# Operand loads of self-attention: from GpSimd's DMA queue to the sync engine's, between ring writes and ring reads

### What does this kernel compute?

```python
r = _sin_rpe(Lq, D, w.dtype)                       # 2*Lq-1 positions
q = (w @ Wq.T).reshape(B, Lq, H, d_head).transpose(0, 2, 1, 3)
k = (w @ Wk.T).reshape(B, Lq, H, d_head).transpose(0, 2, 1, 3)
v = (w @ Wv.T).reshape(B, Lq, H, d_head).transpose(0, 2, 1, 3)
rp = (r @ Wr.T).reshape(2 * Lq - 1, H, d_head).transpose(1, 0, 2)
AC = jnp.einsum('bhid,bhjd->bhij', q + u_bias[None, :, None, :], k)
BD = jnp.einsum('bhid,hjd->bhij', q + v_bias[None, :, None, :], rp)
BD = _rel_shift(BD)                                # row i is moved by its own number of columns
attn = jax.nn.softmax((AC + BD) * scale, axis=-1)
out = jnp.einsum('bhij,bhjd->bhid', attn, v)
```

### Which lines change?

The loads leave GpSimd's program and stand in the sync engine's, behind the ring write of a slot and ahead of the ring read. One load is issued in a slot: queries of the next combination in slot 0 of the current one, its content queries in slot 1, its keys in slots 2 and 3, and in slot 4 (and 6, in one case) a piece of the next head's position rows, which come in four pieces of 1024 columns (two of 128 KB, two of 64 KB) instead of two of 2048 columns (256 and 128 KB). GpSimd keeps the two casts.

```diff
+                pool.wait_ge(s_pad, 2)
+                repeat_queries(0)
+                repeat_content_queries(0)
+                for m in range(NH):
+                    if m + 1 < NH:
+                        repeat_queries(m + 1)
+                    if m >= 1:
+                        repeat_content_queries(m)
+
+            @block.sync
+            def _(sp):
+                sp.dma_start(sel[:, :], d["sel"]).then_inc(s_sel, 16)
+
                 def load(dst, row, parts, m, s):
                     h, b = m // B, m % B
-                    pool.dma_start(dst[row:row + parts.shape[0] * DH, m % 2, 0:L].bitcast(fp32),
+                    sp.dma_start(dst[row:row + parts.shape[0] * DH, m % 2, 0:L].bitcast(fp32),
                                    parts[:, h * DH:(h + 1) * DH, b * L:(b + 1) * L]).then_inc(s, 16)
...
-                def load_positions(h, g):
-                    if g == 0:
-                        rows = rsplit[0:1, h * DH:(h + 1) * DH, :].to_broadcast([2, DH, RW])
+                def load_positions(h, piece):
+                    low, cols = piece // 2, slice(piece % 2 * L, piece % 2 * L + L)
+                    if low:
+                        rows = rsplit[1:2, h * DH:(h + 1) * DH, cols]
                     else:
-                        rows = rsplit[1:2, h * DH:(h + 1) * DH, :]
-                    pool.dma_start(rp[2 * g * DH:(2 + g) * DH, h % 2, :].bitcast(fp32), rows).then_inc(s_rp, 16)
+                        rows = rsplit[0:1, h * DH:(h + 1) * DH, cols].to_broadcast([2, DH, L])
+                    sp.dma_start(rp[2 * low * DH:(2 + low) * DH, h % 2, cols].bitcast(fp32), rows).then_inc(s_rp, 16)
...
+                def load_ahead(s):
+                    m, h, b, k = place_of(s)
+                    if k == 0:
+                        if m + 1 < NH:
+                            sp.wait_ge(s_u, m * TPB + 1)
+                            load_queries(m + 1)
+                    elif k == 1:
+                        if m >= 1:
+                            sp.wait_ge(s_ac, (m - 1) * TPB + 1)
+                            load_content_queries(m)
+                    elif k <= 3:
+                        if m >= 1:
+                            load_keys(m, k - 2)
+                    elif k == 4 or (k == 6 and b == 2):
+                        if b < 3 and h + 1 < H:
+                            load_positions(h + 1, b if k == 4 else 3)
+
                 load_queries(0)
+                for piece in range(4):
+                    load_positions(0, piece)
                 load_content_queries(0)
...
-                for m in range(NH):
-                    h, b = m // B, m % B
-                    pool.wait_ge(s_u, m * TPB + 1)
-                    if m + 1 < NH:
-                        load_queries(m + 1)
-                    if m >= 1:
-                        pool.wait_ge(s_u, m * TPB + 2)
-                        pool.wait_ge(s_ac, (m - 1) * TPB + 1)
-                        load_content_queries(m)
-                        for g in range(2):
-                            pool.wait_ge(s_u, m * TPB + 3 + g)
-                            load_keys(m, g)
-                    if b < 2 and h + 1 < H:
-                        pool.wait_ge(s_u, m * TPB + 5)
-                        load_positions(h + 1, b)
...
                 for s in range(NG + READ):
                     if valid(s):
                         write(s)
+                        load_ahead(s)
                     if valid(s - READ):
                         read(s - READ)
...
                             if b == 0:
-                                pe.wait_ge(s_rp, (h + 1) * 32)
+                                pe.wait_ge(s_rp, (h + 1) * 64)
```

More of the change, by code:

```diff
@@ L410, in _, with repeat_queries, repeat_content_queries @@
                 nc.gpsimd.memset(vh[:, :, :], 0.0).then_inc(s_pad, 1)
+                def repeat_queries(m):
+                    pool.wait_ge(s_qv, (m + 1) * 16)
+                    nc.gpsimd.tensor_copy(qv[2 * DH:KR, m % 2, 0:L], qv[0:DH, m % 2, 0:L]).then_inc(s_twice, 1)
+                def repeat_content_queries(m):
+                    pool.wait_ge(s_kq, (m + 1) * 48)
+                    nc.gpsimd.tensor_copy(qu[HALF + 2 * DH:HALF + KR, m % 2, :],
+                                          qu[HALF:HALF + DH, m % 2, :]).then_inc(s_twice, 1)
+                pool.wait_ge(s_pad, 2)
[9 more added lines that the diff above has]
+                sp.dma_start(sel[:, :], d["sel"]).then_inc(s_sel, 16)
                 def load(dst, row, parts, m, s):
                     h, b = m // B, m % B
-                    pool.dma_start(dst[row:row + parts.shape[0] * DH, m % 2, 0:L].bitcast(fp32),
+                    sp.dma_start(dst[row:row + parts.shape[0] * DH, m % 2, 0:L].bitcast(fp32),
                                    parts[:, h * DH:(h + 1) * DH, b * L:(b + 1) * L]).then_inc(s, 16)
                 rsplit, qsplit = d["rsplit"], d["qsplit"]
-                def load_positions(h, g):
-                    if g == 0:
-                        rows = rsplit[0:1, h * DH:(h + 1) * DH, :].to_broadcast([2, DH, RW])
-                    else:
-                        rows = rsplit[1:2, h * DH:(h + 1) * DH, :]
-                    pool.dma_start(rp[2 * g * DH:(2 + g) * DH, h % 2, :].bitcast(fp32), rows).then_inc(s_rp, 16)
+                def load_positions(h, piece):
+                    low, cols = piece // 2, slice(piece % 2 * L, piece % 2 * L + L)
+                    if low:
+                        rows = rsplit[1:2, h * DH:(h + 1) * DH, cols]
+                    else:
+                        rows = rsplit[0:1, h * DH:(h + 1) * DH, cols].to_broadcast([2, DH, L])
+                    sp.dma_start(rp[2 * low * DH:(2 + low) * DH, h % 2, cols].bitcast(fp32), rows).then_inc(s_rp, 16)
                 def load_queries(m):
@@ L436, in load_keys @@
                         load(kk, HALF + 2 * DH, qsplit[KK, 1:2], m, s_kq)
[L438 to L445, removed]
-                for g in range(2):
-                    load_positions(0, g)
+                def load_ahead(s):
[14 more added lines that the diff above has]
+                            load_positions(h + 1, b if k == 4 else 3)
                 load_queries(0)
+                for piece in range(4):
+                    load_positions(0, piece)
                 load_content_queries(0)
@@ L452, in _ @@
                     load_keys(0, g)
-                pool.wait_ge(s_pad, 2)
-                repeat_queries(0)
-                repeat_content_queries(0)
-                for m in range(NH):
-                    h, b = m // B, m % B
-                    pool.wait_ge(s_u, m * TPB + 1)
-                    if m + 1 < NH:
-                        load_queries(m + 1)
-                    if m >= 1:
-                        pool.wait_ge(s_u, m * TPB + 2)
-                        pool.wait_ge(s_ac, (m - 1) * TPB + 1)
-                        load_content_queries(m)
-                        for g in range(2):
-                            pool.wait_ge(s_u, m * TPB + 3 + g)
-                            load_keys(m, g)
-                    if b < 2 and h + 1 < H:
-                        pool.wait_ge(s_u, m * TPB + 5)
-                        load_positions(h + 1, b)
[L471 to L478, removed]
                 def write(g):
```

### What does the profiler show before the change?

One profiled execution on the slowest core, in us unless ns is written; L12 is line 12 of the kernel. 1 busy time (PEld: TensorE's weight loads), 2 busy tenths in 40 slices (PEclk: granted clock), 3 DMA queues, 4 the chain that ended last, 5 costly groups with the idle time before them and its releaser, 6 DMA issues. The chain is left out here.

```text
span 2468.8 us, 57001 instructions
## 1 busy us (share of the span) xinstructions
PE 2097.3 (85%) x20980; PEld 1674.6 (68%) x20980; DVE 1867.1 (76%) x3583; ACT 1602.2 (65%) x2307; POOL 497.0 (20%) x612
## 2 busy tenths in 40 slices
PE   6959889888898888888988989888677999779993
PEld 3637667677676676766766767777455777778993
DVE  5529788888888898878878888889777777464564
ACT  2438677787787887777777778778234666434551
POOL 1011111111111111111111111111102000645134
PEclk8959999999999999999899999999787999599997
DMA  7779999999999999999999999999104000315454
GB/s 268 277 256 390 364 388 374 383 403 387 376 397 385 404 397 382 389 362 390 368 370 401 379 376 402 370 387 409 47 7 167 2 0 0 91 65 176 141 156 141
DMA packets 273005, 705.33 MB, mean 286 GB/s; under 512 B 75643, under 2 KB 113007, under 8 KB 271727
## 3 DMA queue, kind: packets, MB, share of 16 engines
q1 hardware_dynamic: 207471, 649.25, 69.1%
q0 software_dynamic: 65280, 52.64, 7.4%
HBM read 337.22 MB, written 364.38 MB: 284 GB/s over the span
## 5 line engine op out<-in xcount | busy, mean ns | idle before, releaser
L596 ACT ACTIVATE ub<-pu 128x1152 f32<-128x1152 f32 x512 | 580.4, 1134 | 338.2 <-DMA ring<-ub 198.1
L629 DVE CUSTOM_DVE_ANT_0 sc<-pa,bd 128x1024 f32<-128x1024 f32 x512 | 625.6, 1222 | 164.6 <-PE pa L514 143.7
L622 DVE COPY pt<-pp 128x512 f32<-128x512 f32 x1024 | 660.4, 685 | 60.3 <-PE pp L553 32.3
L589 ACT ACTIVATE sc<-sc,mn 128x1024 f32<-128x1024 f32 x512 | 589.1, 1151 | 15.4 <-DVE mn L629 1.0
L553 PE MATMUL pp<-ident_sb,sc 128*128 128x128 f32 x4096 | 580.5, 287 | 1.0 <-ACT sc L589 1.0
L553 PEld LDWEIGHTS pp<-ident_sb,sc 128*128 128x128 f32 x4096 | 456.2, 145 | 107.0 <-issue 105.5
L510 PE MATMUL pu<-rp,qv 48*128 48x384 f32 (+2 forms) x1920 | 441.1, 348 | 27.5 <-POOL qv L440 15.2
L572 PE MATMUL po<-pt,vh 128*32 128x128 f32 x8192 | 339.2, 285 | 106.5 <-DVE pt L622 95.1
L514 PE MATMUL pa<-kk,qu 48*128 48x512 f32 x1024 | 386.9, 458 | 0.0
L572 PEld LDWEIGHTS po<-pt,vh 128*32 128x32 f32 x8192 | 197.0, 111 | 236.1 <-DVE pt L622 214.9
L510 PEld LDWEIGHTS pu<-rp,qv 48*128 48x128 f32 x1920 | 299.3, 194 | 46.5 <-issue 17.4
(11 more groups left out here) (211 smaller groups left out, 2796.6 us busy)
## 6 DMA issues: line engine op xcount, KB each, us to landing
ring<-ub SPq DMA_DIRECT2D x512, 576.0 KB, 9.7
bd<-ring SPq DMA_DIRECT2D x512, 512.0 KB, 8.7
qsplit<-parts SPq DMA_DIRECT2D x48, 512.0 KB, 4.6
xsort<-zeros SPq DMA_DIRECT2D x16, 624.0 KB, 6.8
sorted_x<-xsort SPq DMA_DIRECT2D x78, 128.0 KB, 2.2
ysort<-zturned SPq DMA_DIRECT2D x78, 128.0 KB, 1.8
qv<-qsplit POOLq DMA_DIRECT2D x64, 128.0 KB, 9.4
qu<-qsplit POOLq DMA_DIRECT2D x64, 128.0 KB, 8.4
```

Of the source, the lines that this page charges most:

```text
L589: nc.scalar.activation(sc[:, g % 4, :], sc[:, g % 4, :], ACT.Exp, scale=-1.0, bias=mn[:, g % 4:g % 4 + 1]).then_inc(s_exp, 1)
L596: nc.scalar.activation(ub[:, g % 4, :].rearrange("p (c n) -> p c n", c=3), pu[:, :, 0:UB], ACT.Copy).then_inc(s_ub, 1)
L622: nc.vector.tensor_copy(pt[:, g % 2, c * 512:(c + 1) * 512], pp[:, c, :]).then_inc(s_pt, 1)
L629: nc.vector.tensor_tensor_reduce(out=sc[:, g % 4, :], in0=pa[:, :], in1=bd[:, g % 4, :], scale=1.0, scalar=3e38, op0=ALU.add, op1=ALU.min, ...
```

### How long did it take before?

| | before |
|---|---|
| time, median of 3 | 2470.48 us |
| time of the profiled execution | 2470.83 us |
| its span | 2468.8 us |
| PE busy | 2097.3 us (85%) |
| DVE busy | 1867.1 us (76%) |
| ACT busy | 1602.2 us (65%) |
| POOL busy | 497.0 us (20%) |
| DMA, sync engine's queue (q1) | 649.25 MB, 69.1% of 16 engines |
| DMA, GpSimd's queue (q0) | 52.64 MB, 7.4% of 16 engines |

### What did the forecast say?

The prediction took ring traffic and TensorE, close together, to bound self-attention, with DMA engines full at the switches. Cheaper load bytes save 36 us: 2470 - 36 = 2434 us, 8 in 10 between 2385 and 2488 us.

### Faster or slower?

Run time went up by 18.4%.

The changed kernel takes 2921.06 us (2920.00 to 2924.68, four runs), the kernel before 2467.37 us (2463.87 to 2475.03, four runs). The ratio is 1.1836, 95% interval 1.1803 to 1.1869: 18% slower, 454 us.

The account below looks back on a forecast made before the run.

Parts of the forecast that it names:

- the DMA engines are full: Self-attention's head and batch switches: queues fill the engines, 93.4% sync engine's and 8.1% GpSimd's, so saved engine time shortens the path.
- the load bytes take 5.8% of the engines' time: Self-attention, 1577 us: 29.20 MB at the sync queue's price take 5.8%, not 8.1%; 2.3% or 36 us go.
- its many small packets: GpSimd's software queue: 48558 small packets, some 600 bytes each, against some 3.9 KB in the sync engine's queue.
- the issues fall into the sync engine's wait for VectorE: Sync engine: one issue more in most slots falls into its 857.6 us wait for VectorE before its reads.
- The new waits of the loads: Sync engine, ahead of the loads: these waits are already met when the write ahead of them is issued.
- The way to a slower kernel that it gave less weight: At 64 switches, loads hold back ring reads behind them, half of 1.4 us each: 2515 us; slower at all 0.19.
- splitting the position rows changes only the largest burst: Position-row loads: cutting them into smaller pieces alters only the largest burst; no time was given for it.

### Why was the prediction wrong?

The main cause: each load of 32 rows (a high and a low part, or two copies, of 16 rows) has an outermost dimension of size 2 and is worked off by two of the 16 DMA engines in the sync engine's queue, and, by what the runs leave, by the same two each time. Every ring write and read is spread over all 16, so it lands when the crowded two have done their share. With these loads issued as two of 16 rows each, the same bytes in the same queue and slots, the kernel takes 2423.75 us instead of 2921.06. That the shape is the cause is shown by this; that the two engines are always the same is inferred from the sizes below.

The sum per engine gives the size. A combination of head and batch has 8 x 1088 KB of ring traffic and 544 KB of loads. Spread evenly that is 578 KB an engine; the kernel with 16-row loads needs 8 x 3.01 us (399 tiles in 1200 us) for it, 24.0 KB/us. With the loads cut to 16 columns the ring's 544 KB an engine take 8 x 2.84 us (423 tiles in 1200 us), again 24.0 KB/us. In the changed kernel 448 KB of the loads (the 128 KB loads, position rows counted a quarter) go to two engines, 224 KB each, so these two carry 544 + 224 + 6 = 774 KB: 32.2 us, or 4.03 us a tile. Measured: 3.99 us. With only the keys' 128 KB load left in the 32-row form, they carry 544 + 64 + 26 = 634 KB, 3.30 us a tile; measured: 1200 us / 368 = 3.26 us. This is an estimate from one rate, and it meets both within 2%. With the 32-row loads in a DMA queue of ScalarE's own it fits less well: the sum is 4.03 us again, and 1200 us / 311 = 3.86 us were measured, 4% less. Were the two engines others each time, all would carry 578 KB in the mean, and the pace of 3.99 us would have no reason in the sum.

The Trainium skill, "DMA: Bandwidth & Descriptors", section "Why a DMA increments its semaphore by 16 and not by 1", states the rule: the number of engines k is the largest up to 16 that divides the slowest dimension (of size above 1) of both access patterns. By that rule these loads get 2 and the 16-row loads 16, and the runs' small packets agree (6720 and 1920). The same section says that the hardware queues take the lowest-numbered k engines and the software queue takes k consecutive ones from a cursor that goes round. No trace here names an engine; the prices of the 32-row form agree with it: 497 us in the sync engine's queue, 442 us in ScalarE's, 38 us in GpSimd's. For GpSimd's queue, though, no run shows how many engines such a load gets: a load spread over more than two could cost as little.

Point by point:

- That the DMA engines are full, so that engine time saved comes off the kernel: right before the change (101.5% by the two queues), and it failed after it. The share is a mean over 16 engines. In the changed kernel it is 0.89 while two engines set the pace.
- That the load bytes take 5.8% of the engines' time in the sync engine's queue instead of 8.1% in GpSimd's, so that 2.3% or 36 us go: this is the step that failed. It priced the bytes as if the queue spread them over the engines as it spreads the ring's; they went to two engines, and 454 us were added. Nor does the queue give the 36 us where the spread is even: with 16-row loads the kernel takes 2431.72 us in GpSimd's queue and 2423.75 us in the sync engine's, 8 us less. Of the 46 us that the latter is faster than the kernel before, 38 come with the shape. Per tile, the engines spend 3.059 us (101.7% of 1200 us on 399 tiles), where the kernel before spent 3.127 us (101.5% of 1300 us on 422): 2.2% less, near the forecast 2.3%, but for the most part by the shape. GpSimd's queue with 16-row loads takes 2.95 share-us per MB (its share times the time, over its bytes: 6.8% of 1200 us / 27.62) instead of 3.61 (8.1% of 1300 us / 29.20). The prediction took its many small packets, 600 bytes in the mean, for a mark of the queue; most of them, 43264 of 65280, were one of the 32-row form.
- That the issues fall into the sync engine's wait for VectorE: held. In the changed kernel it still waits 886.8 us there in 1600 us, and with loads of 16 columns, all issues in place, the kernel takes 2353.21 us. The new waits of the loads, too, cost next to nothing: 5.0 us in the same stretch.
- The way to a slower kernel that it gave less weight, ring reads held back behind the loads in the same queue, 2515 us: the right direction, but not the main mechanism. With 16-row loads the order is the same and the time 2424 us; with 32-row loads in ScalarE's queue no read stands behind them and the time is 2849 us. It may have a part in the 55 us between 442 and 497 us; that was not separated.
- That splitting the position rows changes only the largest burst: not isolated. Of the two kernels with 16-row loads one has the split and the other not (2424 and 2432 us), so it has no visible part in the loss.

The granted clock fell with it, from 0.97 to 0.79 in self-attention, and this is how the loss looks inside TensorE: in the changed kernel a ring write that lands late at 1040 us leaves it busy 0.61 of 2 us, before 1044 us its clock drops from 2.4 to 1.2 GHz, and a second late landing leaves it busy 1.76 of the 4 us behind that. At 1008 us tiles at the lower clock come 4.51 us apart, with TensorE busy all the time and the DMA engines moving 216 GB/s. As an estimate, 0.79 means 42% of 1600 us at the lower level, at most 149 tiles of 4.51 us. But the sum of the two crowded engines gives 4.03 us a tile without the clock, so the lower clock may only have filled time that would have been waited. No run kept the clock up with these loads, and how much it adds stays open. The Trainium skill, "TensorE: Matmul & The Clock Gate", section "HAM oscillation — how this bites in real kernels", describes waits for DMA that take the clock down again and again; the trace at 1040 us agrees, from 1.00 to 0.50 within 4 us of such a wait.

### What carries over to other kernels?

Before a load is moved to another queue, look at the outermost dimension of both of its access patterns: a broadcast or a pair of parts in front of the rows confined it to that many engines here, and that had a price of 38 us in one queue and 497 us in another. A DMA of 32 rows from two parts is better two DMAs of 16. When landings get longer while the mean DMA share falls (12.6 us against 9.7, 0.89 against 1.02), suspect a few crowded engines. That share and landing look as before does not clear them: with one 128 KB load in eight tiles on two engines the kernel lost 128 us at a share of 1.00 and a median landing of 9.8 us. The count of small packets shows it in both: in the hardware queues its differences fit one for each engine that a DMA uses, in the software queue they do not.

### What was not expected of the hardware?

- 448 KB on two engines among 9248 KB in eight tiles cost 18% of the kernel. The share hides it: the sync engine's queue took 88.4% of 1600 us for 474.63 MB, 2.98 share-us per MB, against 2.59 (101.7% of 1200 us for 471.74 MB) with the 16-row loads. Two engines can hold at most some 12.5 of the 88.4 points, so the other fourteen show packets in work for about 87% of the time, where 550 KB at 24.0 KB/us would need 72% of eight tiles of 3.99 us. As an estimate, then, the packets of the fourteen last longer too; why stays open.
- A 32-row load in the software queue came with 208 more small packets than the two 16-row loads that replace it. In the hardware queues it came with 30 fewer.
- Issuing the 16-row loads from ScalarE, which is busy 2.56 us in a slot (instructions of 1134, 273 and 1151 ns), cost nothing that shows: 0.977 of the kernel before, against 0.981 with the sync engine issuing them, and the intervals overlap (2406.95 and 2423.75 us). Whether the queue of its own helps was not separated.
